# State scan of a two-layer hybrid network: rates and step sizes as nine rows for each feature, with more constant products on TensorE

**Profile.** One profiled execution on the slowest core, in us unless ns is written; L12 is line 12 of the kernel. 1 busy time (PEld: TensorE's weight loads), 2 busy tenths in 40 slices (PEclk: granted clock), 3 DMA queues, 4 the chain that ended last, 5 costly groups with the idle time before them and its releaser, 6 DMA issues. The chain is left out here.

```text
span 887.3 us, 16366 instructions; the slowest of 8 cores (884.3 to 887.3 us)
## 1 busy us (share of the span) xinstructions
PE 765.9 (86%) x6407; PEld 541.6 (61%) x6407; DVE 539.9 (61%) x853; ACT 520.8 (59%) x962; POOL 335.1 (38%) x255
## 2 busy tenths in 40 slices
PE   7588788888889899899878899899887998787997
PEld 5354456666657467467645467467644886455876
DVE  2784599999954855764643765774652335543524
ACT  5456588888835865775554875875544831334831
POOL 0259788888830650650072660560153000000000
PEclk9698989999999999999999999999999999979999
DMA  8153001111012300300000300400500200000300
GB/s 263 47 156 127 13 23 30 33 46 28 8 48 83 80 1 13 84 1 1 2 2 4 92 2 1 95 1 1 196 1 1 69 28 1 1 1 1 97 1 12
DMA packets 20524, 37.54 MB, mean 42 GB/s; under 512 B 3936, under 2 KB 15840, under 8 KB 19808
## 3 DMA queue, kind: packets, MB, share of 16 engines
q1 hardware_dynamic: 20448, 36.50, 14.7%
HBM read 25.41 MB, written 1.61 MB: 30 GB/s over the span
## 5 line engine op out<-in xcount | busy, mean ns | idle before, releaser
L3259 DVE TENSOR_TENSOR_SCAN arena<-banks,arena 128x1024 f32<-128x1024 f32 x64 | 140.6, 2264 | 2.4 <-ACT banks L3170 2.3
L3284 POOL TENSOR_TENSOR arena<-arena 128x1024 f32<-128x1024 f32 x56 | 130.6, 2356 | 20.8 <-ACT arena L3176 20.6
L1919 POOL TENSOR_TENSOR arena<-arena 128x512 f32<-128x512 f32 x32 | 51.3, 1603 | 87.1 <-DMA arena<-arena 87.1
L3170 ACT ACTIVATE banks<-banks 128x1020 f32<-128x1020 f32 x64 | 64.6, 1009 | 24.0 <-PE banks L3030 23.2
L131 PE MATMUL banks<-w_constants_norm 128*128 128x256 bf16 x473 | 65.2, 279 | 9.3 <-PEq L2817 5.9
L1288 ACT ACTIVATE arena<-banks,arena 128x256 f32<-128x256 f32 x128 | 55.8, 474 | 21.7 <-PE banks L1247 21.7
L556 DVE TENSOR_REDUCE arena<-banks 128x4 f32<-128x1024 f32 (+1 forms) x48 | 49.8, 1046 | 29.7 <-PE banks L543 24.2
L3176 ACT COPY arena<-banks 128x512 f32<-128x512 f32 x112 | 60.6, 597 | 5.8 <-PE banks L3054 5.6
L131 PEld LDWEIGHTS banks<-w_constants_norm 128*128 128x128 bf16 x473 | 46.4, 100 | 26.5 <-issue 14.4
L1257 PE MATMUL banks<-arena 128*128 128x256 f32 x256 | 59.6, 389 | 0.0
L3030 PE MATMUL banks<-arena 128*128 128x255 bf16 x256 | 40.4, 282 | 21.8 <-DVE arena L3259 18.9
(11 more groups left out here) (353 smaller groups left out, 1672.4 us busy)
## 6 DMA issues: line engine op xcount, KB each, us to landing
arena<-arena SPq DMA_DIRECT2D x48, 128.0 KB, 2.3
arena<-in_l_ffn SPq DMA_DIRECT2D x1, 4197.0 KB, 17.0
arena<-scratch_g SPq DMA_DIRECT2D x16, 256.0 KB, 7.3
w_l_ffn<-in_l_ffn SPq DMA_DIRECT2D x1, 3864.5 KB, 19.5
arena<-in_term_picks SPq DMA_DIRECT2D x2, 1536.0 KB, 11.7
arena<-arena SPq DMA_DIRECT2D x32, 64.0 KB, 2.0
w_ssm_scan<-in_ssm_scan SPq DMA_DIRECT2D x1, 1545.5 KB, 18.5
arena<-scratch_d SPq DMA_DIRECT2D x64, 16.0 KB, 1.8
```

What stands on the lines that cost most here:

```text
L1919: pool.tensor_tensor(half[b][:, g, :], half[b][:, g, :], sin_w, ALU.mult).then_inc(sides[b].sem, 1)
L3170: act.activation(bank, bank, ACT.Exp).then_inc(decayed.sem, 1)
L3259: dve.tensor_tensor_scan(own(n), line(decay_bank[n % 2]), own(n), 0.0, ALU.mult, ALU.add)\
L3284: pool.tensor_tensor(four(h[par][:, m * 1024:m * 1024 + 1024]), four(buffer_of(t, n)), Bs[par].unsqueeze(1).to_broadcast([128, 4, SEQ]), A ...
```

**Old kernel.**

| what | value |
|---|---|
| median of 3 runs | 888.52 us (888.29 to 889.57) |
| the profiled execution | 889.08 us |
| its span on the slowest core | 887.3 us (cores 884.3 to 887.3) |
| PE, DVE, ACT, POOL busy | 765.9, 539.9, 520.8, 335.1 us |
| the scan stage | about 97 to 253 us |
| mean granted TensorE clock of a core | 0.971 to 0.977 of full speed |

**Computes.**

```python
delta = jax.nn.softplus(dr @ Wdt + bdt)
A = -jnp.exp(A_log)                      # 128 features x 128 states
def step(h, inputs):
    dt, bt, ct, xt = inputs
    dA = jnp.exp(dt[:, :, None] * A)
    h = dA * h + dt[:, :, None] * bt[:, None, :] * xt[:, :, None]
    y = jnp.sum(h * ct[:, None, :], axis=-1)
    return (h, y)
_, ys = jax.lax.scan(step, h0, seq)
```

**Patch.** The rates A are exponentiated, negated and split into three bf16 parts as one 128 x 128 block in the projection stage, sent to device memory, and fetched so that the nine products of parts of a feature stand on nine partitions (0 to 8 or 64 to 72). The step sizes are stored three times for each part and fetched in the same order, with the three parts of the input on partitions 32 to 34 or 96 to 98. An exponent product then reads nine rows in place of 128, an input product three rows and a block of ones in place of 96 rows and a one-hot block. The host arrays of the one-hot blocks are gone (a weight group of 1545.5 KB becomes one of 64 KB), and so are the eight operations that made the rate rows and the eight that spread them. In each half of each unit, two more products of constants stand ahead of the inputs.

```diff
@@ stack_stage
-            if beside is not None:
-                beside.act(act)
...
                 pool.memset(beside.loads.diagonals, 0.0).then_inc(beside.loads.diagonals_clear.sem, 1)
-                for step in range(5):
-                    beside.row_step(pool, step)
...
                 beside.deltas.wait_sent(sp)
+                beside.fetch(sp)
                 beside.loads.fetch_ahead(sp)
@@ attention_stage
             dve_m.skip(dve, 0, *(f"r{n}" for n in range(8)))
-            if beside is not None:
-                for step in range(5, 8):
-                    beside.row_step(dve, step)
...
-            if beside is not None:
-                beside.spread(pool, range(8))
@@ GroupLoads
-            for n, dmas in (("d", len(TERMS)), ("u", PARTS), ("b", 1), ("c", 1)))
-        self.DS, self.US = ([k.arena.take_bf16(n * SEQ) for _ in range(2)] for n in (2, 1))
+            for n, dmas in (("d", 4), ("u", 4), ("b", 1), ("c", 1)))
+
+        self.rows = [k.arena.take_bf16(16 * SEQ) for _ in range(2)]
...
+    def by_pair(self, sp, g, scratch, first, landed):
+        par, rows, cols = self.cut(g)
+        for n in range(4):
+            e, j = n // 2, n % 2
+            to = self.rows[par][64 * e + first:64 * e + first + scratch.shape[0], :]
+            sp.dma_start(to.rearrange("p (m j t) -> p m j t", m=8, j=2)[:, :, j, :],
+                         scratch[:, rows, cols].rearrange("k (m n) t -> k m n t", n=4)[:, :, n, :])\
+                .then_inc(landed[par].sem, 16)
+
     def inputs(self, sp, g):
-        par, rows, cols = self.cut(g)
-        for n in range(PARTS):
-            sp.dma_start(self.US[par][32 * n:32 * n + 32, :], self.k.scratch[f"u{n}"][rows, cols])\
-                .then_inc(self.u_in[par].sem, 16)
+        self.by_pair(sp, g, self.k.scratch["u"], 32, self.u_in)
 
     def decays(self, sp, g):
-        par, rows, cols = self.cut(g)
-        for n, (d, _) in enumerate(TERMS):
-            sp.dma_start(self.DS[par][16 * n:16 * n + 16, :].rearrange("p (g t) -> p g t", g=2),
-                         self.k.scratch[f"d{d}"][rows, cols].rearrange("(g p) t -> p g t", g=2))\
-                .then_inc(self.d_in[par].sem, 16)
+        self.by_pair(sp, g, self.k.scratch["d"], 0, self.d_in)
...
-class DecayRows:
...
+class DecayRates:
+    def __init__(self, k, a_log, rates):
+        self.k, self.a_log, self.rates = k, a_log, rates
+        self.looked, self.chain = Count(k, "decay_exp", 2), Count(k, "decay_parts", 5)
+        self.sent, self.landed = Count(k, "rates_sent", 16 * PARTS), Count(k, "rates_landed", 64)
+        self.low = [k.arena.take_bf16(128) for _ in range(PARTS)]
+
+    def exponential(self, act):
+        rows = self.a_log
+        self.k.weights.wait(act, "ssm_scan")
+        act.activation(rows, rows, ACT.Exp).then_inc(self.looked.sem, 1)
+        act.wait_ge(self.looked.sem, self.looked.at(1))
+        act.activation(rows, rows, ACT.Identity, scale=-1.0).then_inc(self.looked.sem, 1)
+
+    def parts(self, pool):
+        rows, low, chain = self.a_log, self.low, self.chain
+        pool.wait_ge(self.looked.sem, self.looked.at(2))
+        for n in range(PARTS):
+            pool.tensor_copy(low[n], rows).then_inc(chain.sem, 1)
+            if n < PARTS - 1:
+                pool.wait_ge(chain.sem, chain.at(2 * n + 1))
+                pool.tensor_tensor(rows, rows, low[n], ALU.subtract).then_inc(chain.sem, 1)
+                pool.wait_ge(chain.sem, chain.at(2 * n + 2))
+
+    def send(self, sp):
+        for n in range(PARTS):
+            sp.wait_ge(self.chain.sem, self.chain.at(2 * n + 1))
+            sp.dma_start(self.k.scratch["a"][n::3].rearrange("k d n -> d k n"),
+                         self.low[n].unsqueeze(1).to_broadcast([128, 3, 128])).then_inc(self.sent.sem, 16)
+
+    def fetch(self, sp):
+        sp.wait_ge(self.sent.sem, self.sent.at(16 * PARTS))
+        for d in range(4):
+            e, j = d // 2, d % 2
+            sp.dma_start(self.rates[64 * e:64 * e + 9, :].rearrange("p (m j n) -> p m j n", m=32, j=2)[:, :, j, :],
+                         self.k.scratch["a"].rearrange("k (m d) n -> k m d n", d=4)[:, :, d, :])\
+                .then_inc(self.landed.sem, 16)
@@ Deltas.send
-                sp.dma_start(scratch[f"d{n}"][:, self.cols(i)], self.d_low[i][n]).then_inc(self.sent.sem, 16)
+                sp.dma_start(scratch["d"][3 * n:3 * n + 3, :, self.cols(i)].rearrange("k d t -> d k t"),
+                             self.d_low[i][n].unsqueeze(1).to_broadcast([128, 3, TILE])).then_inc(self.sent.sem, 16)
                 sp.wait_ge(self.u_cast[i].sem, self.u_cast[i].at(n + 1))
-                sp.dma_start(scratch[f"u{n}"][:, self.cols(i)], self.u_low[i][n]).then_inc(self.sent.sem, 16)
+                sp.dma_start(scratch["u"][n, :, self.cols(i)], self.u_low[i][n]).then_inc(self.sent.sem, 16)
@@ project_with_deltas_stage (ScalarE, GpSimd, SyncE)
             act.activation(variance, variance, ACT.Exp, scale=-0.5).then_inc(root.sem, 1)
+            rates.exponential(act)
             deltas.take_ranks(act)
...
             pool.tensor_tensor(centered, centered, variance, ALU.mult)
+            rates.parts(pool)
...
+            rates.send(sp)
             deltas.send(sp, B, C)
@@ scan_stage (TensorE)
-                for i in range(4):
-                    d = 4 * m + i
-                    last = pe.matmul(decay_bank[n % 2][:, i // 2, i % 2 * SEQ + 1:i % 2 * SEQ + SEQ],
-                                     selected[dg][:, d * 128:d * 128 + 128],
-                                     DS[par][:, d // 16 * SEQ + 1:d // 16 * SEQ + SEQ], start=True, stop=True)
+                for j in range(2):
+                    for e in range(2):
+                        own, at = slice(64 * e, 64 * e + 9), 2 * (units * dg + m) + j
+                        last = pe.matmul(decay_bank[n % 2][:, e, j * SEQ + 1:j * SEQ + SEQ],
+                                         rates[own, at * 128:at * 128 + 128],
+                                         grouped[par][own, (2 * m + j) * SEQ + 1:(2 * m + j) * SEQ + SEQ],
+                                         start=True, stop=True)
                 last.then_inc(spread_d.sem, 1)
...
                     for i in range(2):
-                        d = 4 * m + 2 * half + i
-                        last = pe.matmul(ring(t, n, half)[:, i * SEQ:i * SEQ + SEQ],
-                                         pick[0:96, d * 128:d * 128 + 128], US[par][0:96, :], start=True, stop=True)
+                        own = slice(64 * half + 32, 64 * half + 35)
+                        last = pe.matmul(ring(t, n, half)[:, i * SEQ:i * SEQ + SEQ], k.cb["ones"][own, :],
+                                         grouped[par][own, (2 * m + i) * SEQ:(2 * m + i) * SEQ + SEQ],
+                                         start=True, stop=True)
...
-                        inputs(t, n + 2, idle=0 if 2 <= m < 6 else (1 if m == 7 else 3))
+                        inputs(t, n + 2, idle=2 if 2 <= m < 6 else (3 if m == 7 else 5))
...
+            pe.wait_ge(prepared.landed.sem, prepared.landed.at(64))
             for dg in range(trips):
@@ l0_attn_a, l0_attn_a_groups
-    selected = [k.arena.take_bf16(4096) for _ in range(4)]
+    rates = k.arena.take_bf16(64 * 128)
...
-    scan = {"pick": bf16_pairs(pick.reshape(128, -1)),
-            "a_rows": np.tile(i[A + "A_log"].reshape(8, 16, 128).transpose(1, 0, 2).reshape(16, 1024), (8, 1)),
-            "row_part": own.reshape(128, 3), "row_feature": np.tile(np.eye(16, dtype=f), (8, 1))}
-    return g, scan
+    return g, {"a_log": i[A + "A_log"]}
```

More of the change, by code:

```diff
@@ L702, in stack_stage, with attention_stage @@
     k.arena.used = used
-def attention_stage(k, name, QS, KS, v, mx, outs, causal, scale, beside=None):
+def attention_stage(k, name, QS, KS, v, mx, outs, causal, scale):
     nc = k.nc
@@ L2792, in wait_sent, with project_with_deltas_stage @@
         sp.wait_ge(self.whole.sem, self.whole.at(32))
-def project_with_deltas_stage(k, name, src, wq, wk, wv, q, kk, v, deltas, B, C, qn, kn, rope, eps, inner):
+def project_with_deltas_stage(k, name, src, wq, wk, wv, q, kk, v, deltas, rates, B, C, qn, kn, rope, eps, inner):
     nc = k.nc
@@ L2958, in _, with scan_stage @@
         def _(sp):
+            rates.send(sp)
             deltas.send(sp, B, C)
             k.weights.take(sp, "term_picks", "constants_bf16")
-def scan_stage(k, name, xh, w, cst, selected, loads, project, put_in, out, big):
+def scan_stage(k, name, xh, w, prepared, loads, project, put_in, out, big):
     nc = k.nc
@@ L2983, in scan_stage @@
     xs = [k.arena.take(SEQ) for _ in range(2)]
-    DS, US, Bs, Cs = loads.DS, loads.US, loads.Bs, loads.Cs
+    rates, grouped, Bs, Cs = prepared.rates, loads.rows, loads.Bs, loads.Cs
     readers, diag, sums = loads.diagonals, big.take(128), big.take(256)
@@ L2987, in scan_stage @@
     diagonal = readers.rearrange("p (c r s) -> p c r s", c=8, s=36)[:, :, :, 0:4]
-    pick = cst["pick"].bitcast(BF16)
```

(19 more changed lines are left out.)

**Outcome.** Change in run time: +7.0%.

The changed kernel took 948.81 us against 888.86 us, 60 us more, where 887.8 us had been forecast. Its four executions took 942.77, 943.17, 954.45 and 955.07 us; the one of 943.17 us is counted as slow, and the ratio is that of the fast ones: 1.0696 times as long, with an interval of 1.0652 to 1.074.

A forecast was written before the change was run, and what follows sets the result against it. VectorE was taken to bound the scan, with VectorE and GpSimd work limiting the attention ahead of it; -1.1 -0.5 -0.3 +0.6 +0.9 -0.3 = -0.7 us gave 887.8 us, between 884.8 and 891.2.

The forecast's parts named there:

- VectorE bounds the scan and TensorE follows: In the scan, VectorE runs back to back, 2.19 us for each scan, and TensorE keeps up.
- the strongest way to the other side: In the scan, nine- and three-row products lower TensorE's clock, so TensorE paces it: about 892 us; slower overall 0.27.
- The low stretch that the kernel before has near 114 us may shrink: In the first trip of the scan, a short stretch of low clock may shrink: -0.3 us.
- Four more constant products cost a read-out unit 0.04 us more than the scan takes, absorbed by slack: In steady read-out units, TensorE needs 0.04 us over 2.19; 0.18 us over four units, under some 0.27 us slack.
- +0.9 us: In the scan's first two units, the added constant products stand ahead of decay products VectorE waits for: +0.9 us.
- the attention stage gains 1.6 us: In attention, rate-row operations and one-hot blocks go: 1.1 us before the first row maximum, 0.5 us at the end.
- stacking 0.3 us: In the stacking stage, an exponential of 1.05 us leaves ScalarE, worth about 0.3 us.
- projection loses 0.6 us: Ahead of the rank copies, two small ScalarE operations are added where TensorE already waits 1.33 us: about +0.6 us.

**Why the prediction was wrong.**

**The main cause.** The changed kernel took 948.8 us, 60 us more than before, because TensorE ran half to two thirds of the state scan at its lower clock (0.50, 1.2 GHz; in the profiled execution from 126 to 216 us on every core) once the products of the scan read only 9 and 3 rows. With these products at 128 rows again, zeros in the rows that are not theirs, and everything else of the change kept, the kernel took 888.76 us, 0.9998 times the kernel before, and its clock was 1.00 all through the scan. With 64 rows it took 901.81 us at full clock from 128 us on. So of the 60 us, some 47 (948.8 - 901.8) went with the step from 64 rows to 9 and 3, which is where the clock goes from full to half for a hundred microseconds: at full clock a half of eight units takes 20.17 us with the thin products and 20.34 us with 64 rows, so these 47 us are the clock's. The other 13 (901.8 - 888.8) went with the step from 128 to 64, of which the changes between heights, at 0.10 us each, take most: a half of eight units at full clock takes 20.34 us with 64 rows and 19.19 us with 128, and eight halves make 9.2 us of that. A lower clock in the first 33 us (0.84 on average) is in the rest.

The sum closes on the slowest core of the profiled execution (955.07 us, 6.3 us over the median). It ran about four of its eight halves at 33.58 us and four at about 20.17 us, against 18.65 us before: 4 x 14.93 + 4 x 1.52 = 65.8 us. Measured from the first scan to the last it is 214.6 against 147.6 us, 67.0 more. The first scan is 2.6 us earlier and the rest of the kernel behind the last scan 1.6 us longer, which gives the 66.0 us between the two spans.

**What was predicted, step by step.**

- *VectorE bounds the scan and TensorE follows.* True of the kernel before, and taken over to the changed one without pricing the risk. In the changed kernel TensorE is the engine without a pause, and VectorE waits 44 us for exponentials.
- *The clock falling for products of few rows was named as the strongest way to the other side, at about 892 us.* The mechanism was right, and its price, some 3.5 us, was about 17 times too small. The price was not worked out by the unit. That would have given it: at half clock a read-out unit's work, some 2.2 us at full clock by the prediction's own figures, is near 4.4 us, and 4.55 us was measured, against 2.19 us. A single half of eight units at the lower clock took 14.9 us more than before (33.58 against 18.65 us). A rival that turns an engine with no slack into one of half speed has to be priced by the unit.
- *The low stretch that the kernel before has near 114 us may shrink, worth 0.3 us.* This is the step that failed most. That stretch was a warning: in the kernel before the clock falls there and is back by 120 us. In the changed kernel it falls at about the same place and comes back only between 215 and 220 us on seven cores and near 250 us on the eighth.
- *Four more constant products cost a read-out unit 0.04 us more than the scan takes, absorbed by slack.* Wrong by a factor of six. (Four times the 0.04 us is 0.16 us, not the 0.18 us that the prediction has; that changes nothing.) The unit took 2.43 us in the kernel before with these products added, 0.24 us over the scan's 2.19. The step read the 0.39 us for which the weight loads waited as TensorE's slack. But the loads of a read-out run ahead of its products: 0.81 us of loads, while the products hold TensorE for 1.02 us (184.34 to 185.36 us with all products at 128 rows). By the products the engine was free for only 0.2 us of each such unit: in the kernel before the read-out products start at 183.45 us and the next exponent products at 184.66 us, 1.21 us later. The extra products alone on the kernel before took 892.23 us, 3.3 us more; +0.9 us had been counted for them.
- *Work on the way into the scan: the attention stage gains 1.6 us, stacking 0.3 us, projection loses 0.6 us.* Net -1.3 us was forecast. The scan stage began 2.1 us earlier on the slowest core, and 1.6 us by the median of the eight cores, which is near the forecast, but the parts were not as forecast. On the slowest core of either kernel ScalarE's two new operations lengthened TensorE's wait from 1.33 to 1.87 us, close to the 0.6 us assumed, but the projection stage ended 1.1 us later although its work had begun 1.0 us earlier: the granted clock between 18 and 41 us was 0.65 where it had been 0.77. Stacking gained 0.3 us, as counted, and attention 2.9 us (31.1 against 34.0 us) where 1.6 had been counted. The clock has a part in this as well: on the four cores where the attention stage had a clock of 1.00 it took 31.1 us, and on the four where it was 0.90, as on most cores before, 32.5 us.
- *Not in the sum at all: what it costs to change the height of the products.* Two constant products take 0.22 us to the next group between products of 128 rows and 0.32 us between thin ones. At full clock this brings a read-out unit from 2.43 to 2.62 us, though the exponent products overlap in pairs and give 0.11 us back. The Trainium skill, TensorEngine Tiling (Array Packing), section Key Properties, says that changing the tiling mode drains TensorE, and that different tiles can run in parallel. The traces agree with both: 0.10 us for a change, and 0.32 us in place of 0.45 us for the four exponent products.

**Which products matter.** With the input products alone at 128 rows, and the exponent products still at 9, the kernel took 889.21 us, with the clock at 1.00 from 120 us on. With the exponent products alone at 128 rows it took 919.49 us. The thin input products are the costly ones, but mainly by their direct cost: they stand between constant products, so the height changes around each pair, and a half of eight units took 21.54 us at full clock against 18.65 us before, some 23 of the 30.6 us. The lower clock has a share only on three of the eight cores, where it was down again until 126 to 143 us. Neither kind of thin product alone held the clock down for a hundred microseconds on any core; with both thin it was down from 126 to 216 us on all eight.

**What stays open.** Without the extra constant products the kernel with thin products took 909.67 us, 39 us less than with them. Part of this is plain: at the lower clock TensorE paces the scan and each product costs about 0.21 us. But the clock also behaved otherwise. It rose and fell several times (0.66 on average from 132 us on) and did not stay at 0.50 for a hundred microseconds. Why more full-height products, with TensorE never idle, went with a longer low stretch is not explained by any run. Nor is it shown what it is about the thin products that the clock answers to: the rows of one product, the share of TensorE's time that thin products take (0.32 us for the four exponent products of a unit, 0.64 us for the four input products) or their place between full ones. The steps taken were 128, 64, and 9 and 3 rows; nothing between 64 and 9 was run.

**What to carry to other kernels.**

A product that reads fewer rows takes no less time by itself (two input products take 0.39 us with 3 rows and 0.38 us with 128), and many such products can keep TensorE at half its clock: in a stage where TensorE has little slack, keep the height with zero rows (the kernel that did so took 0.9998 times the time of the kernel before), or confine thin products to one place in the unit (with only the exponent products thin the kernel took 889.21 us). When a stage shows even a short stretch at the lower clock, price the case in which it lasts, unit by unit. And take TensorE's slack from where its products end, not from the waits of its weight loads, which run ahead.

**What the runs showed of the hardware that was not expected.**

- TensorE stayed at the lower clock for 100 us and more while it was busy without a pause (90.00 of 90.00 us at 0.50, from 126 to 216 us). The Trainium skill, TensorE: Matmul & The Clock Gate, section What's actually happening, says that the throttled state is the default and that activity releases it, by how busy TensorE has been. By the busy time of this trace it should have been released, so here page and measurement differ and the measurement decides: with products of 9 and 3 rows the engine was busy and the clock stayed low, and with zero rows added to the same products the clock was 1.00.
- Zeros count like data for this: the weights of the run with 128 rows hold 9 and 3 rows that are not zero, and its clock was 1.00.
- A change between products of different height costs 0.10 us at full clock and 0.11 us at the lower one: there two constant products take 0.54 us to the next group and five take 1.18 us, so one takes 0.213 us and the change 0.11 us.
- Exponent products of 9 rows at rows 0 and 64 overlap: 0.32 us for four, the change of height behind them included, against 0.45 us for four of 128 rows.
